# Second attention of a two-layer block: a new order of the products, and the products for the row maxima issued once

**Profiler page.** How to read it: one execution, slowest core, us unless ns; L and a number is a source line. 1 busy time by engine, 2 the same in 40 slices (tenths; PEclk the granted TensorE clock), 3 DMA queues, 4 the chain that set the end, 5 groups by cost and what they waited for, 6 DMA issues and landing times. The chain is left out here.

```text
span 1734.0 us, 19118 instructions
## 1 busy us (share of the span) xinstructions
PE 1309.8 (76%) x6327; PEld 921.3 (53%) x6327; DVE 1022.2 (59%) x1700; ACT 634.8 (37%) x1198; POOL 755.3 (44%) x742
## 2 busy tenths in 40 slices
PE   2769999999999999999999966682069999951000
PEld 1547767767767777677777745572034444421000
DVE  5645665556556665565566565641056777536888
ACT  1323433334333334333433322520016666643223
POOL 2336765757656667666765664420000012031017
PEclk7889999999999999999999988786559999965555
DMA  4211122121221221212112040035630000000001
GB/s 164 61 46 50 50 66 74 55 86 55 68 68 55 67 60 51 72 51 72 48 57 62 27 139 1 1 47 68 73 47 2 2 2 2 2 1 0 0 0 49
DMA packets 71651, 82.32 MB, mean 47 GB/s; under 512 B 6729, under 2 KB 40681, under 8 KB 71554
## 3 DMA queue, kind: packets, MB, share of 16 engines
q1 hardware_dynamic: 69682, 78.38, 17.7%
q10 hardware_dynamic: 1872, 2.72, 0.4%
HBM read 70.68 MB, written 2.28 MB: 42 GB/s over the span
## 5 line engine op out<-in xcount | busy, mean ns | idle before, releaser
L1156 DVE TENSOR_REDUCE nm<-banks 128x2 f32<-128x1024 f32 x128 | 153.8, 1221 | 54.6 <-PE banks L727 54.4
L727 PE MATMUL banks<-ksT,qsT 48*128 48x512 f32 x512 | 99.8, 472 | 89.9 <-DVE nm L1156 66.3
L1619 POOL TENSOR_TENSOR sw<-sw,sinT 128x512 f32<-128x512 f32 x80 | 103.2, 1290 | 142.1 <-ACT sw L1349 142.1
L1398 ACT ACTIVATE yTh<-yF 128x512 fp32r<-128x512 f32 x64 | 40.4, 632 | 324.3 <-DVE yF L1015 324.3
L1631 POOL TENSOR_TENSOR dec<-gb,gcol 128x512 f32<-128x512 f32 x64 | 70.3, 1098 | 202.2 <-DVE Sd L981 194.4
L1502 ACT ACTIVATE Pb<-banks 128x512 f32<-128x512 f32 x256 | 132.5, 597 | 56.9 <-PE banks L748 56.7
L1674 POOL TENSOR_TENSOR acc<-acc,hh 128x512 f32<-128x512 f32 x8 | 10.5, 1317 | 294.8 <-DVE hh L1057 294.8
L727 PEld LDWEIGHTS banks<-ksT,qsT 48*128 48x128 f32 x512 | 50.3, 213 | 136.1 <-DVE nm L1156 90.2
L579 PE MATMUL banks<-st,qt 128*128 128x128 f32 x384 | 82.3, 299 | 52.8 <-DVE Sd L981 27.7
L527 PE MATMUL banks<-hTh,wgh 128*128 128x512 f32 x256 | 121.6, 475 | 0.0
L953 DVE SCALAR_TENSOR_TENSOR gs<-tg,banks 128x512 f32<-128x512 f32 x64 | 44.0, 688 | 119.0 <-ACT tg L1356 119.0
(11 more groups left out here) (303 smaller groups left out, 3495.8 us busy)
## 6 DMA issues: line engine op xcount, KB each, us to landing
gb<-g_scr SPq DMA_DIRECT2D x64, 256.0 KB, 3.4
raw<-in_wmod SPq DMA_DIRECT2D x40, 256.0 KB, 2.7
raw<-in_wo SPq DMA_DIRECT2D x32, 256.0 KB, 2.7
raw<-in_wq SPq DMA_DIRECT2D x31, 256.0 KB, 2.6
raw<-in_wg SPq DMA_DIRECT2D x31, 256.0 KB, 2.7
qsT<-hl SPq DMA_DIRECT2D x96, 64.0 KB
mt<-mods_scr SPq DMA_DIRECT2D x12, 256.0 KB, 17.1
stg<-in_wmod SPq DMA_DIRECT2D x2, 1024.0 KB
```

Source lines behind the costliest of these rows:

```text
L727: mm = pe.matmul(banks[2 * z_ + g], q_[64 * g:64 * g + 48, p % 4, i * 128:(i + 1) * 128], k_[64 * g:64 * g + 48, p // 4, :], start=True, s ...
L1156: ve.tensor_reduce(nm[:, b, i, p:32:16], pairs[z_][:, :].rearrange("p (g t) -> p g t", g=2), AX.X, ALU.max, negate=True).then_inc(*v_nm.up ...
L1398: ac.activation(yTh[:, :, :], yF[:, :, :], ACTF.Copy).then_inc(*a_yh.up(s))
L1619: po.tensor_tensor(s_[:, :], s_[:, :], sinT[:, :], ALU.mult).then_inc(*g_rope.up("sin", kind, t, n))
```

**Timings so far.**

- time, median of 2 runs: 1739.74 us (1735.3 to 1744.17)
- time of the profiled execution: 1735.76 us
- its span: 1734.0 us
- TensorE matmul busy: 1309.8 us, 76%
- VectorE busy: 1022.2 us, 59%
- ScalarE busy: 634.8 us, 37%
- GpSimd busy: 755.3 us, 44%
- mean granted TensorE clock: 0.864 of full speed

**Task.**

```python
xq = (x @ wq + bq).reshape(B, S, H, D)
xk = (x @ wk + bk).reshape(B, S, KV, D)
xv = (x @ wv + bv).reshape(B, S, KV, D)
q = _rope(xq, cos, sin)
k = _rope(xk, cos, sin)
k = jnp.repeat(k, REP, axis=2)
v = jnp.repeat(xv, REP, axis=2)
scores = jnp.einsum('bqhd,bkhd->bhqk', q, k) / jnp.sqrt(jnp.float32(D))
probs = jax.nn.softmax(scores.astype(jnp.float32), axis=-1)
out = jnp.einsum('bhqk,bkhd->bqhd', probs, v).reshape(B, S, E)
```

**Change tried.** Each pass A issues its two matmuls once instead of twice (the second pair wrote the same values to the same banks). The scores of one key tile come as two matmuls, one pass A, one matmul, one pass A, one matmul; before, they came as one pass A, two matmuls, one pass A, two matmuls. The third part of the maxima (their transposes) follows the fourth pass A of the next quad instead of the third. The scores of a quad's first key tile are issued before the last `pv` of the quad before it, where they had come after it.

```diff
-            for turn in range(2):
-                for g in range(2):
-                    mm = pe.matmul(banks[2 * z_ + g], q_[64 * g:64 * g + 48, p % 4, i * 128:(i + 1) * 128], k_[64 * g:64 * g + 48, p // 4, :],
-                                   start=True, stop=True)
+            for g in range(2):
+                mm = pe.matmul(banks[2 * z_ + g], q_[64 * g:64 * g + 48, p % 4, i * 128:(i + 1) * 128], k_[64 * g:64 * g + 48, p // 4, :],
+                               start=True, stop=True)
             mm.then_inc(*p_a.up(b, p, i))
...
-                    if Q and k < 3:
-                        E.max_part((Q - 1) // 8, (Q - 1) % 8, k, E.spin() if k == 2 else None)
+                    if Q and k in (0, 1, 3):
+                        part = min(k, 2)
+                        E.max_part((Q - 1) // 8, (Q - 1) % 8, part, E.spin() if part == 2 else None)
...
         def scored(Q, kt):
-            for pr in range(2):
-                line.step()
-                if Q > 8 or Q == 8 and kt > 2:
-                    pending.step()
-                for g in range(2):
-                    E.scores_b(Q // 8, Q % 8, kt, pr, g, E.spin())
+            b, qd = Q // 8, Q % 8
+            E.scores_b(b, qd, kt, 0, 0, E.spin()), E.scores_b(b, qd, kt, 0, 1, E.spin())
+            line.step()
+            if Q > 8 or Q == 8 and kt > 2:
+                pending.step()
+            E.scores_b(b, qd, kt, 1, 0, E.spin())
+            line.step()
+            if Q > 8 or Q == 8 and kt > 2:
+                pending.step()
+            E.scores_b(b, qd, kt, 1, 1, E.spin())
 
         for _ in range(16):
             line.step()
+        scored(0, 0)
         for Q in range(16):
             b, qd = Q // 8, Q % 8
             for kt in range(4):
-                if kt == 0:
-                    scored(Q, 0)
                 if kt < 3:
                     scored(Q, kt + 1)
+                elif Q < 15:
+                    scored(Q + 1, 0)
                 E.pv(b, qd, kt)
```

**Outcome.** New time over old: 0.9723, so faster.

The time fell from 1734.77 us (median of 10 runs) to 1684.05 us (median of 11 runs): a ratio of 0.9723, 95% interval 0.9677 to 0.9768. That is some 50 us less. The profiled execution has a span of 1690.7 us, 43.3 us under that of before.

The account below looks back on a forecast made before the run. TensorE was taken to bound the quads, with VectorE's floor at 10.3 us. Some 1.9 us saved per quad over sixteen quads gave 30 us, cut by a third for the clock to about 22 us: 1717 us, range 1692 to 1752.

Parts of the forecast that it names:

- TensorE sets the pace, because it is busy 48.59 of 50 us.: In the quads TensorE was taken as the limit, busy 48.59 of 50 us, with VectorE and ScalarE idling because of it.
- Eight pairs at 0.24 us are 1.9 us per quad.: In each quad, removing eight pairs of matmuls at 0.24 us of TensorE each was to save 1.9 us.
- The new order gives 0.5 to 1 us, and splitting the second pair of scores costs 1 us.: Per quad: earlier scores and an undrained boundary save 0.5 to 1 us; splitting gives back 0.24 us per key tile, about 1.
- The sum for a quad: All savings in one quad together: some 1.9 us, from 14.3 to about 12.4 us; sixteen quads would give 30 us.
- The three terms: Per quad: 1.9 us saved by removed pairs, 0.5 to 1 us by the order, about 1 us given back by splitting.
- The first sixteen passes give little.: At the start of the stage, the first sixteen passes gain little, since the reduction of 1.22 us paces them.
- The clock takes a third of the gain away.: In the quads, a TensorE unloaded to some 80% meets half-clock stretches; a third of the gain goes, about 22 us remain.
- The fear: Clock low for most quads: 59 us longer, about 1799 us, half of that likelier; slower by over 2% had chance 0.11.

**Why the prediction was wrong.**

The prediction was 1717 us with a range of 1692 to 1752 us; the time is 1684.05 us. The direction was right, but 22 us of gain were forecast and some 50 us measured. Two steps failed. The new order was put at next to nothing for a quad, 0.5 to 1 us gained and about 1 us given back, and measured 1.95 us. And a third of the gain was taken away for a falling clock, which did not fall in the first eight quads and rose sooner at the start.

**The main cause** is the new order. With the new order alone, the products still issued twice, the kernel took 1709.87 us (ratio 0.9858, 0.9786 to 0.9931), and a quad took 12.35 us instead of 14.30 us. The products issued once then took off the rest, down to 11.81 us a quad; without the new order they made the kernel slower (1755.56 us, ratio 1.0111).

Within the order the boundary weighs most: the next quad's first scores ahead of a quad's last output product. With the whole change but the old boundary the kernel took 1736.89 us, ratio 0.9986 (0.9946 to 1.0025), no gain at all. It acts twice. On the path, ScalarE no longer runs dry while two output products follow each other: a quad at full clock takes 11.81 us with it and 12.58 us without, some 12 us over fifteen quads. And with the products issued once it keeps the clock up: without it the granted clock fell to 0.50 in nearly every quad, 92 us at the lower level, and with it there were 10 us. Of the 43.8 us by which the stage was longer without it, that leaves some 32 us.

**"TensorE sets the pace, because it is busy 48.59 of 50 us."** Half right. TensorE's in-order queue set the pace, but part of its time was a wait, and its recorded busy time covered that. The window of one quad read 97% busy before (13.83 of 14.30 us) and 97% after (11.50 of 11.81 us), with sixteen matmuls fewer. What its weight loads waited for in one quad of the kernel before, 1346.78 to 1361.08 us (us in total, times, longest), with L748 the scores and L758 the output product:

```profile
PEld banks L758 <- ACT Pb L1502: 1.6, 4, 0.9
PEld banks L748 <- ACT Pb L1502: 1.6, 4, 0.4
```

These are waits for an exponential: a score needs one of three banks freed, an output product needs its result. Some of this passes beside the matmul ahead, so it is no measure of the time lost. And the chain of waits of the kernel before shows two output products in a row at the quad's boundary, then the transposes of the maxima (L738) behind a chain on VectorE, 2.5 us long (start us, us, what):

```profile
1349.52 2.04 PE banks L758 x16
1351.55 0.67 PE banks L727 x4
...
1352.28 1.11 issue
1353.39 0.17 DVE nmp L1166
1353.56 1.13 DVE nm L1156
...
1354.82 0.60 PE banks L738 x4
```

In the kernel after (L726 pass A, L737 the transposes of the maxima, L747 the scores, L757 the output product, L767 its transpose) a quad's chain is:

```profile
1331.31 0.60 PE banks L767 x4
...
1331.93 0.27 DVE rd L1175
...
1332.22 0.50 DVE hh L1179 x2
...
1333.59 1.00 PE banks L757 x8
1334.59 0.43 PE banks L747 x2
...
1336.21 1.04 PE banks L757 x8
...
1337.76 0.60 ACT Pb L1501
...
1338.50 0.60 PE banks L737 x4
1339.10 0.42 PE banks L747
1339.52 1.00 PE banks L757 x8
```

No two output products stand in a row, and the transposes of the maxima follow an exponential, not the chain of reductions on VectorE.

**"Eight pairs at 0.24 us are 1.9 us per quad."** This term was mis-sized. The duration was right, but not all pairs lay on the path. Taken away in the old order they gave 14.30 to 13.62 us, 0.68 us; in the new order 12.35 to 11.81 us, 0.54 us. The rest of their time, it follows, stood where TensorE would have waited anyway.

**"The new order gives 0.5 to 1 us, and splitting the second pair of scores costs 1 us."** This was mis-sized the other way, and it is the larger miss. The order alone took a quad from 14.30 to 12.35 us, 1.95 us. Added part by part to the products once, the boundary gave 0.92 us (13.62 to 12.70), the later place of the transposes 0.26 us (to 12.44), and scores ahead of the passes, split pair and all, 0.63 us (to 11.81). What the split costs by itself was not run; with the scores ahead it did not show as a cost.

**The sum for a quad** was 12.4 us and the measured step is 11.8 us, so two misses partly cancelled: 1.2 to 1.4 us too much for the pairs, and some 2 us too little for the order. The three terms as given add up to 1.4 to 1.9 us, and the prediction took the upper end. The seven full-clock steps gave 17.3 us where 13 were forecast, the last eight 15.4 us where 15 were; that the last eight agree is luck, since the terms were wrong both ways and the clock moved there. Some 5 us of the miss come from the base: the prediction counted from 1739.74 us, a median of two runs, and the median of ten is 1734.77 us.

**"The first sixteen passes give little."** Right for the passes: with the products once alone, the first score came 18.7 us behind the first row maximum instead of 21.4 us. What was left out is the first quad, part of which runs at half clock, and the sooner rise of the clock. Up to the first output transpose the stage gained 9.3 us, where the sum had 1.9 us for one quad.

**"The clock takes a third of the gain away."** This step failed in sign. It read one row of another stage (TensorE 0.78 busy, clock 0.78) as a law of the busy share. After the change the clock was 1.00 in the first eight quads, and it had risen 27 us behind the first row maximum instead of 37 us. The fear was not idle, though: issuing the products once in the old order did bring the clock down (mean 0.78 from 1310 to 1410 us), and the kernel took 1755.56 us, 1.1% more than before. The removal of work that looked like the gain was a loss until the order was changed too.

The Trainium skill, page "TensorE: Matmul & The Clock Gate", section "A second HAM failure mode: psum-queue depth-cycling", tells of a kernel in which TensorE idles briefly between groups of matmuls as it cycles through PSUM banks, and whose clock goes up and down for it. The traces here agree in that the clock goes up and down: with the old boundary and the products once it fell at about 1321, 1348, 1365 and 1379 us, each time back to 1.00 between. That brief idling is the reason is not shown here: TensorE's record reads 97.60 of 100 us busy from 1310 to 1410 us in that kernel.

**What stays open.** Which measure of TensorE's work the clock follows is not settled. With the products once and the old order in a key tile, moving one group of scores over the boundary, with the same instructions, ended the falls in the first eight quads (mean clock 0.78 to 0.99 from 1310 to 1410 us, 1755.56 to 1722.37 us). But with the products twice the clock was 1.00 with the old boundary too, so the second pairs kept it up as well. A thin stretch came ahead of the falls looked at (8 matmuls in 2 us at full clock), yet the kernel before has stretches of 9 in 2 us at the same place without a fall. Issuing every second pass's products twice, in the kernel with the old boundary, cut the time at the lower level from 92 to 48 us but not to nothing, and brought the kernel only to 1731.51 us.

**What to carry to other kernels.**

Where an in-order engine waits for buffers inside its own queue, ask of each product whether it stands in a wait or ahead of the first link of the chain; a new order adds no work and was worth more here than deleting some (1.95 us a quad against 0.54 to 0.68 us). Feed the next block's first product ahead of the last one of this block, so that no engine runs dry at the seam. Redundant matmuls can be what keeps the clock up: judge their removal by the granted clock of the whole stage, not by the step at full clock. And compare two executions from the start of the changed stage: here up to 11.2 us of difference had passed before it.

**What the runs showed of the hardware that was not expected.**

- Fewer matmuls made a kernel slower: with the products once alone, 256 matmuls fewer, 72 us more at the lower clock and a time 1.1% longer, although a quad at full clock was 0.68 us shorter.
- Two kernels with nearly the same step at full clock (12.44 and 12.58 us) and the same number of matmuls in it had mean granted clocks of 1.00 and 0.83 from 1310 to 1410 us; only the order of the matmuls in the quad differs.
- The clock can hold through thin stretches: 9 matmuls in 2 us, recorded 1.54 us busy, at the boundary of a quad in the kernel before, at 1.00 from 1306 to 1428 us.
- A pair of 512-column matmuls on rows 0 to 47 and 64 to 111 shows as one interval of 0.39 to 0.41 us in the rows shown, and a stage made of such groups reads 97% busy whether it has 93 or 76 matmuls in its window.
